# Attention's P times V in fp32, with V and a block of ones as one stationary operand of 64 columns

## What was changed

P stays in fp32 and is written once, in one of four buffers. V is kept in fp32 beside 32 columns of ones for each head (`v_ones`), and this operand of 64 columns is now the stationary one, with P moving in up to 512 columns; the two heads of a pair go to output rows 0 to 63 and 64 to 127. The output has features and row sums on partitions and queries on columns, the way that the output product wants it. So the row sums are inverted on 32 partitions at a time over 512 columns (`invert`), and multiplied in (`divide`). The move of the turned maximum goes from VectorE to ScalarE, and `turn_m` now stands before the next head's scores.

```diff
-        v_high = region(TAIL_W + 5 * TT * D, TT * H * VW // 2).bitcast(F16).rearrange("p (t h d) -> p t h d", t=TT, h=H)
-        v_low16 = hs_flat[:, 0:TT * D].rearrange("p (t h d) -> p t h d", t=TT, h=H)
-        e32 = (region(TAIL_W + 2 * TT * D, PCOLS), qu_flat.bitcast(F32)[:, 0:PCOLS])
-        p16 = [h32_flat[:, n * (PCOLS // 2):(n + 1) * (PCOLS // 2)].bitcast(F16) for n in range(3)] \
-            + [ea_flat[:, 4 * K - PCOLS // 2:4 * K].bitcast(F16)]
-        p_hi, p_lo = p16[0:2], p16[2:4]
+        v_ones = region(0, 2 * TT * D).rearrange("p (t h s d) -> p t h s d", t=TT, h=H, s=2)
+        e32 = (region(TAIL_W + 2 * TT * D, PCOLS), qu_flat.bitcast(F32)[:, 0:PCOLS], h32_flat[:, 0:PCOLS],
+               region(TAIL_W + 5 * TT * D, PCOLS))
...
-            set_m(0)
-            set_m(1)
+                pool.tensor_tensor(att_t[:, g, :, 1], att32[g % 2].rearrange("p (i t) -> p i t", i=TT), att_t[:, g, :, 0],
+                                   ALU.subtract).then_inc(att_low, 1)
+
             for h in range(H):
-                if h + 2 < H:
-                    set_m(h + 2)
-                low_p(h)
-                if h >= 7 and h % 4 == 3:
-                    att_rest((h - 7) // 4)
+                set_m(h)
+                if h >= 8 and h % 4 == 0:
+                    att_rest(h // 4 - 2)
+            att_rest(HG - 2)
...
             def exps(h, g):
                 a, b = P_SPAN[g]
-                src = ps_all[:, a:b]
                 act.wait_ge(st_mm, 2 * h + g + 1)
-                if h >= 2:
-                    act.wait_ge((p_low_first, p_low_rest)[g], h - 1)
-                act.activation(e32[h % 2][:, a:b], src, ACT.Exp, bias=aw[:, 68:69], scale=aw[:, 67:68]).then_inc(e_set, 1)
-                if h >= 2:
-                    act.wait_ge(pv_mm, h - 1)
-                act.activation(p_hi[h % 2][:, a:b], src, ACT.Exp, bias=aw[:, 68:69], scale=aw[:, 67:68]).then_inc(p_high, 1)
+                if h >= 4:
+                    act.wait_ge(pv_mm, h // 2 - 1)
+                act.activation(e32[h % 4][:, a:b], ps_all[:, a:b], ACT.Exp, bias=aw[:, 68:69], scale=aw[:, 67:68]).then_inc(e_set, 1)
+
+            def keep_m(h):
+                act.wait_ge(m_turned, h + 1)
+                act.activation(qa_rows(h, slice(96, P)), S_BANK[2][96:P, :].bitcast(F16)[:, K:2 * K], ACT.Copy).then_inc(m_kept, 1)
 
             def att_halves(g):
-                act.wait_ge(att_set, 4 * (g + 1))
-                act.activation(att16[:, g, :, 0], att32[g % 2], ACT.Copy).then_inc(att_high, 1)
-
+                act.wait_ge(att_set, 2 * (g + 1))
+                act.activation(att_t[:, g, :, 0], att32[g % 2].rearrange("p (i t) -> p i t", i=TT), ACT.Copy).then_inc(att_high, 1)
...
+            def invert(pair):
+                dve.wait_ge(pv_mm, pair + 1)
+                if pair >= 2:
+                    dve.wait_ge(att_set, pair - 1)
+                for k in range(2):
+                    ins = dve.reciprocal(sum_r[pair % 2][64 * k:64 * k + HD], PV_BANK[pair % 2][64 * k + HD:64 * k + 2 * HD, :])
+                ins.then_inc(att_rsum, 1)
+
+            def divide(pair):
+                dve.wait_ge(att_rsum, pair + 1)
+                if pair >= 4:
+                    dve.wait_ge(att_high, pair // 2 - 1)
+                    dve.wait_ge(att_low, pair // 2 - 1)
                 for k in range(2):
...
+                    ins = dve.tensor_tensor(att32[pair // 2 % 2][at:at + HD], PV_BANK[pair % 2][64 * k:64 * k + HD, :],
+                                            sum_r[pair % 2][64 * k:64 * k + HD], ALU.mult)
+                ins.then_inc(att_set, 1)
...
-            low_v(TT - 1)
+            dve.wait_ge(v_set_act, 2)
+            copy_v(TT - 1)
             for h in range(H):
-                if h + 1 < H:
-                    keep_m(h + 1)
-                low_p(h)
                 if h + 2 < H:
                     for k in range(4):
                         s_maximum(h + 2, k)
-                if 3 <= h < H - 1 and h % 2 == 1:
-                    normal((h - 3) // 2)
-                if h == H - 2:
-                    normal(H // 2 - 2)
-            normal(H // 2 - 1)
+                if h >= 4 and h % 2 == 0:
+                    invert(h // 2 - 2)
+                    divide(h // 2 - 2)
+            for pair in range(H // 2 - 2, H // 2):
+                invert(pair)
+                divide(pair)
...
-            def pv(h):
-                if h == 0:
-                    pe.wait_ge(v_high_set, TT)
-                    pe.wait_ge(v_low_set, TT)
-                pe.wait_ge(p_low_first, h + 1)
-                pe.wait_ge(p_low_rest, h + 1)
-                pair = h // 2
-                if pair >= 2 and h % 2 == 0:
-                    pe.wait_ge(att_set, 2 * (pair - 1))
-                for i in range(TT):
-                    o = PV_BANK[pair % 2][:, ((h % 2) * TT + i) * VW:((h % 2) * TT + i) * VW + HD + 1]
-                    for b in range(i + 1):
-                        at = P_AT[b] + (i - b) * P
-                        hi, lo = p_hi[h % 2][:, at:at + P], p_lo[h % 2][:, at:at + P]
-                        mm(o, hi, v_high[:, b, h, 0:HD + 1], b == 0, False, skip_group_check=True)
-                        mm(o[:, 0:HD], hi, v_low16[:, b, h], False, False, skip_group_check=True)
-                        ins = mm(o, lo, v_high[:, b, h, 0:HD + 1], False, b == i, skip_group_check=True)
-                ins.then_inc(pv_mm, 1)
+            def pv(pair, half):
+                if pair == 0 and half == 0:
+                    pe.wait_ge(v_set_act, 2)
+                    pe.wait_ge(v_set_dve, 2)
+                    pe.wait_ge(v_ones_set, 1)
+                if half == 0:
+                    pe.wait_ge(e_set, 4 * pair + 4)
+                    if pair >= 2:
+                        pe.wait_ge(att_set, pair - 1)
+                for b in ((0, 3), (1, 2))[half]:
+                    for k in range(2):
+                        h = 2 * pair + k
+                        ins = mm(PV_BANK[pair % 2][64 * k:64 * k + 64, b * P:K], v_ones[:, b, h].rearrange("p s d -> p (s d)"),
+                                 e32[h % 4][:, P_AT[b]:P_AT[b] + K - b * P],
+                                 b == 0, b == TT - 2, skip_group_check=True, tile_position=(0, 64 * k))
+                if half == 1:
+                    ins.then_inc(pv_mm, 1)
...
             def attention_out(g):
-                pe.wait_ge(att_in[g], 16)
+                pe.wait_ge(att_high, g + 1)
+                if g < HG - 1:
+                    pe.wait_ge(att_low, g + 1)
+                else:
+                    pe.wait_ge(last_att_low, 1)
...
+            pe.wait_ge(v_set_act, 2)
             for h in range(H):
-                if h == 0:
-                    pe.wait_ge(v_high_set, TT - 1)
-                    pe.wait_ge(v_low_set, TT - 1)
                 st_product(h)
+                if h + 1 < H:
+                    turn_m(h + 1)
                 if h + 2 < H:
                     for k in range(3):
                         s_product(h + 2, k)
-                if h + 1 < H:
-                    turn_m(h + 1)
-                if h >= 1:
-                    pv(h - 1)
+                if h >= 2:
+                    pv(h // 2 - 1, h % 2)
                 if h + 2 < H:
                     s_product(h + 2, 3)
-            pe.wait_ge(att_set, H - 2)
-            attention_out(0)
-            pv(H - 1)
-            for g in range(1, HG):
+            pv(H // 2 - 1, 0)
+            pv(H // 2 - 1, 1)
+            pe.wait_ge(att_set, H // 2 - 1)
+            for g in range(HG):
                 attention_out(g)
```

More of the change, by code:

```diff
@@ L81 @@
 S_R = 2.0 ** 12
-VW = HD + 2
 PCOLS = 1280
@@ L162, in slot_kernel @@
         hwh = region(0, 12 * K).bitcast(F16).rearrange("p (a q t) -> p a q t", a=2, q=12)
-        att_t = region(0, 4 * GU).bitcast(F16).rearrange("p (g i a t) -> p g i a t", g=HG, i=TT, a=2)
-        att16 = region(4 * GU, 4 * GU).bitcast(F16).rearrange("p (g i a d) -> p g i a d", g=HG, i=TT, a=2)
-        att32 = [region((8 + n) * GU, GU).rearrange("p (i d) -> p i d", i=TT) for n in range(2)]
+        ATT_AT = 2 * TT * D
+        att_t = region(ATT_AT, 4 * GU).bitcast(F16).rearrange("p (g i a t) -> p g i a t", g=HG, i=TT, a=2)
+        att32 = [hs[:, :, :, :].rearrange("p a c k -> p (a c k)").bitcast(F32)[:, n * K:(n + 1) * K] for n in range(2)]
+        sum_r = [hs[:, :, :, :].rearrange("p a c k -> p (a c k)").bitcast(F32)[:, n * K:(n + 1) * K] for n in (2, 3)]
         TAIL_W = TAIL_UNITS * GU
@@ L252, in tail_src @@
             return w[j * P:(j + 1) * P, bass.ds((g - first) * D, D)] if k < 3 else w[j * P:(j + 1) * P, :]
-        TAIL_SET = 6
+        TAIL_SET = 5
         SWAP = (2, 6)
@@ L261, in slot_kernel @@
             sem(n) for n in ("s_mm", "s_max", "m_set", "m_turned", "m_kept"))
-        st_mm, e_set, p_high, p_low_first, pv_mm, att_set, att_high, att_low = (
```

(94 more changed lines are left out.)

## What the kernel has to compute

```python
def _L0_attn_ref(x, w_qkv, w_out, q_norm_w, k_norm_w):
    ...
    q = _rmsnorm(_rope(q), q_norm_w)
    k = _rmsnorm(_rope(k), k_norm_w)
    scale = 1.0 / np.sqrt(D)
    attn = jnp.einsum('bqhd,bkhd->bhqk', q, k) * scale
    causal = jnp.tril(jnp.ones((T, T), dtype=bool))
    attn = jnp.where(causal[None, None], attn, -jnp.inf)
    attn = jax.nn.softmax(attn, axis=-1)
    out = jnp.einsum('bhqk,bkhd->bqhd', attn, v).reshape(B, T, C)
    return out @ w_out.T
```

## Where the time went without the edit

| | |
|---|---|
| time, median of 3 runs | 1533.22 us (1532.66 to 1534.22) |
| the profiled execution | 1533.24 us, span 1531.4 us |
| busy over the span | PE 97%, DVE 57%, ACT 39%, POOL 10% |
| busy from 1356 to 1437 us (81 us) | PE 59.7, DVE 55.2, ACT 54.9, POOL 36.6 us; granted clock 0.83 |
| exps of one head (four ACT instructions) | 777, 769, 989, 996 ns |
| 56 fp32 matmuls of 512 columns from 5.78 us | 24.47 us |

### Profiler output for the unedited kernel

How to read it: one execution, slowest core, us unless ns; L and a number is a source line. 1 busy time by engine, 2 the same in 40 slices (tenths; PEclk the granted TensorE clock), 3 DMA queues, 4 the chain that set the end, 5 groups by cost and what they waited for, 6 DMA issues and landing times.

```text
span 1531.4 us, 23893 instructions
## 1 busy us (share of the span) xinstructions
PE 1485.2 (97%) x7382; PEld 690.1 (45%) x7382; DVE 876.9 (57%) x1866; ACT 594.3 (39%) x1129; POOL 156.1 (10%) x296
## 2 busy tenths in 40 slices
PE   9999999999999999999999999999999999887799
PEld 5444444444444444444444444444444444445443
DVE  2487887777535555554555356666665563666543
ACT  1845454444222444443232123444433321467431
POOL 0111111111000000000000000000000020444400
PEclk9999999999999999999999999999999999998999
DMA  8266666655334333321112323333321212000100
GB/s 317 78 184 184 190 190 169 153 155 148 113 96 97 110 96 98 108 89 55 48 49 75 103 76 96 102 103 96 103 89 52 92 42 76 1 1 9 22 1 28
DMA packets 150320, 149.13 MB, mean 97 GB/s; under 512 B 87680, under 2 KB 87936, under 8 KB 150272
## 3 DMA queue, kind: packets, MB, share of 16 engines
q1 hardware_dynamic: 150000, 147.46, 33.4%
q0 software_dynamic: 272, 1.05, 0.2%
HBM read 105.48 MB, written 25.17 MB: 85 GB/s over the span
## 4 chain that ended last, share of the span: by engine, by line
PE 84%; DVE 7%; ACT 3%; POOL 2%; issue 2%; DMA 0%; DVEq 0%; POOLq 0%; ACTq 0%
PE banks L1415 83%; DVE aw L1288 1%; POOL ea L588 1%; POOL ea L605 1%; ACT qu L634 0%; PE banks L1649 0%; DVE ea L1080 0%; DVE ea L1169 0%; DVE pn L920 0%; ACT ea L670 0%; PE banks L1685 0%; PE banks L1418 0%; ACT ea L664 0%; DVE rb L1052 0%; ACT pn L658 0%
## 5 line engine op out<-in xcount | busy, mean ns | idle before, releaser
L1415 PE MATMUL banks<-qu,pt 128*128 128x512 f16 x2304 | 529.4, 379 | 5.9 <-DVE qu L1071 3.4
L1415 PE MATMUL banks<-ah,pn 128*128 128x512 f16 x2304 | 528.8, 379 | 2.4 <-DVE ah L1100 2.3
L1415 PEld LDWEIGHTS banks<-qu,pt 128*128 128x128 f16 x2304 | 224.6, 98 | 280.4 <-DVE ea L1080 5.4
L1415 PEld LDWEIGHTS banks<-ah,pn 128*128 (+1 forms) x2304 | 223.2, 98 | 280.2 <-issue 14.9
L714 ACT ACTIVATE ea<-banks,st 128x512 f32<-128x512 f32 x192 | 149.2, 777 | 506.9 <-DVE st L1090 506.9
L1100 DVE SCALAR_TENSOR_TENSOR ah<-ea,st,ah 128x512 f16<-128x512 f32 x192 | 144.3, 752 | 151.6 <-ACT ah L719 151.6
L1088 DVE TENSOR_REDUCE st<-banks 128x1 f32<-128x512 f32 x192 | 132.6, 691 | 109.5 <-PE banks L1415 109.5
L719 ACT ACTIVATE ah<-ea,st 128x512 f16<-128x512 f32 x192 | 138.6, 722 | 81.6 <-DVE st L1098 81.6
L1415 PE MATMUL banks<-pn 128*128 128x512 f16 (+1 forms) x608 | 163.3, 425 | 2.2 <-DVE pn L920 1.0
L1103 DVE SCALAR_TENSOR_TENSOR acc<-ea,st,acc 128x512 f32<-128x512 f32 x192 | 143.2, 746 | 0.0
L1415 PE MATMUL banks<-hs,wr 128*128 128x512 f16 x576 | 129.2, 379 | 0.2
(11 more groups left out here) (235 smaller groups left out, 1078.2 us busy)
## 6 DMA issues: line engine op xcount, KB each, us to landing
pt<-pt_scratch SPq DMA_DIRECT2D x128, 256.0 KB, 2.6
wr<-weight_units SPq DMA_DIRECT2D x84, 256.0 KB, 2.6
cx<-in_ctx SPq DMA_DIRECT2D x64, 256.0 KB, 2.9
pt_scratch<-pt SPq DMA_DIRECT2D x64, 256.0 KB, 2.9
weight_units<-wr SPq DMA_DIRECT2D x28, 256.0 KB, 2.9
cx<-in_wqkv_t SPq DMA_DIRECT2D x24, 256.0 KB, 2.7
cx<-in_w_t SPq DMA_DIRECT2D x24, 256.0 KB, 2.7
cx<-in_w SPq DMA_DIRECT2D x24, 256.0 KB, 2.7
```

The lines of the kernel that those rows point to most:

```text
L1415: return pe.matmul(o, w, r, start=start, stop=stop, **kw)
```

## A guess before measuring

VectorE was to become the bound: heads 2 to 6 to 1382.4 us, plus 63.3 (pairs), 14.5 (maxima), 7.8 (gaps), 2.5 (end) gave 1470.5, 22.7 us later; less 1.5 for V's low half. Forecast 1554 us, range 1541 to 1568.

## On the chip

The kernel now needs 2.3% more time.

The changed kernel takes 1568.20 us (median of 4 runs, 1567.61 to 1569.61) against 1533.72 us for the kernel before (median of 4 runs, one more than in the table of before), a ratio of 1.0228 (95% interval 1.0215 to 1.0241): 34.5 us slower. The profiled execution has a span of 1565.9 us, where it was 1531.4.

A forecast was written before the change was run, and what follows sets the result against it.

The forecast's parts named there:

- The main cause: VectorE, attention stage: two 32x512 reciprocals a pair replace one of 128x8; with eight maxima 11.2 us against 9.7, becoming the bound.
- A reciprocal costs 6.1 ns a column, 3.3 us for 512.: VectorE inversion: from 161 ns for 1 column and 252 for 16, 6.1 ns each further column, about 3.3 us for 512.
- A pair costs VectorE 7.9 us for inversion and division.: VectorE, each pair: two reciprocals of 3.3 us and two multiplications of 0.69 us, 7.9 us; eight pairs 63.3 us.
- Heads ahead of the first reciprocal take 3.8 us each.: Attention stage, heads 2 to 6: about 3.8 us each from 1363.4 us, reaching 1382.4.
- One gap of 1.95 us a pair, because the turn stands ahead of the next scores.: VectorE idles once a pair, from the maxima's end over GpSimd's steps and the turn to fresh scores; four gaps, 7.8 us.
- TensorE's part stays small, and it has no place in the sum.: TensorE, attention stage: its fp32 products were taken as small, about 1.1 us a head.
- 1.1 us a head for the products, even without overlap of the column tiles.: TensorE: an fp32 matmul of 512 columns every 0.44 us, so a head's 1280 columns cost about 1.1 us.
- What follows the stage stays as it is.: Behind the attention stage: no added time was forecast; the stage's end moves from 1447.8 to 1470.5 us, 22.7 us later.
- V's low half: Dropping V's low half was forecast to return some 1.5 us.
- The strongest case against the forecast: VectorE: a 512-column reciprocal streams in about 0.7 us, the ring at 3.8 us a head sets the stage; about 1514 us.

## Afterwards

### Why the direction was right and the size too small

The main cause is the one forecast. The row sums came out on partitions, one value for each of 512 query columns, so VectorE inverts 32 rows of 512 columns for each of the 16 heads, and a reciprocal goes column by column at 3.36 us for 512. With the 16 reciprocals replaced by an instruction of 0.69 us the changed kernel took 1522.5 us in place of 1568.2, and was faster than the kernel before, 1532.7 us beside that run. With only these reciprocals added to the kernel before, that one took 1577.8 us. One reciprocal over both heads of a pair, 8 in place of 16, took 1540.9 us.

The time was forecast as 1554 us, with a range to 1568; it came out at 1568.2. The step that failed is the one that left TensorE out of the sum: VectorE waited for it twice in each of the four pairs that still have maxima of two heads behind them, 16.6 us in all where 7.8 us were forecast, because half of P times V stands ahead of a score product and because TensorE runs that stretch at half clock. Point by point:

- *A reciprocal costs 6.1 ns a column, 3.3 us for 512.* Right. The estimate came from two instructions of 1 and 16 columns, and the measured 3355 ns is (3355 - 161) / 511 = 6.25 ns a column, where a maximum costs about 1.1 ns (692 ns for 512 columns and 281 for 128: 411 / 384). The Trainium skill, page "VectorE: DVE Perf Modes", section "First, the fixed hardware budget", says that the reciprocal is an iterated divide on two slices of VectorE's pipe "with a repeat count of 8". The measured cost fits an instruction that takes several steps for each column, though it is not eight times that of a plain one: it is 4.9 times 688 ns.
- *A pair costs VectorE 7.9 us for inversion and division.* Slightly short: 8.17 us, from one pair's start to the next at the end of the stage, 2.1 us over eight pairs.
- *Heads ahead of the first reciprocal take 3.8 us each.* Right: head 1's maxima ended at 1361.4, those of head 6 at 1380.4, 19.0 us for five heads. So the stage without wide reciprocals in it does run faster than the 4.84 us a head of before. The forecast gave no working for its 3.8, and it hit a mean: a head took 3.43 us without P times V in it and 4.01 with it.
- *One gap of 1.95 us a pair, because the turn stands ahead of the next scores.* The mechanism was right, the term a little small: the four gaps were 2.2 to 2.4 us, 9.2 us in all, 1.4 more than forecast. With the cheap instruction in the reciprocals' place, and TensorE at full clock, they were 1.75 to 1.93 us, so what exceeds the forecast goes with the lower clock. With the turn moved behind three score products that gap was gone, the other one grew to 2.8 to 3.2 us, and the kernel took 1560.0 us.
- *TensorE's part stays small, and it has no place in the sum.* This is the step that failed. The fourth score product of each head stands behind half a pair's P times V, so its maximum waited 1.6 to 2.0 us in every pair, four times, 7.3 us that the sum lacked. With that score product put first the wait was gone and the kernel took 1557.9 us, 10.3 us less. The wait was that long because TensorE stood idle for some 6.5 us while VectorE inverted, and started again at half clock: half a pair's P times V took 2.15 us there, and 1.23 us ahead of the first reciprocal. The granted clock was 0.79 from 1380 to 1452 us; with the reciprocals replaced it was 1.00 from 1380 to 1430 us, and the same wait was 0.49 us. By that, some 2 of the 7.3 us are the order alone and 5.4 come with the lower clock, an estimate, as no run changed the clock alone. The Trainium skill, page "TensorE: Matmul & The Clock Gate", section "What's actually happening", says that the lower clock of 1.2 GHz is the default and activity lifts it to 2.4; the trace agrees, with 0.61 us for the four transposes behind each idle stretch of 6.5 us and 0.40 us for the same four later in the pair.
- *1.1 us a head for the products, even without overlap of the column tiles.* The number came close, 1.23 us at full clock, for wrong reasons that cancelled. The rows of 56 fp32 matmuls in 24.47 us are two rows for each matmul of the program: P times V has 16 products of 512 columns and 32 rows of that shape (16, 8 and 8 by the buffer that they read), and the 56 rows themselves are the kernel's first 28 products. So one fp32 product of 512 columns takes about 0.87 us, not 0.44, and 1280 columns in series would be 2.2 us a head. What made up for it is the overlap: the two heads' rows start 0.01 us apart and the pair costs as one. The Trainium skill, page "TensorE: Matmul & The Clock Gate", section "Part 3: Packing small matmuls — row/col tiling", says that matmuls on different tiles of the array run at the same time; the trace agrees for these two column tiles of 64.
- *What follows the stage stays as it is.* Nearly: from the first sum behind the stage to the end of the span it was 85.4 us after and 83.6 before. The first twelve matmuls of the expert layer ran at half clock, 4.45 in place of 2.76 us. In the kernel with the score product put first the twelve take 2.76 us again, so this part hangs on where TensorE's clock stands at that moment.

The sum, with what each term missed: pairs 2.1, first gaps 1.4, second gaps 7.3, the maxima with their small steps 1.3, the clock behind the stage 1.7, less 0.5 us for an earlier start (2.0 us where 1.5 were forecast for V's low half, which is no longer made): 13.3 of the 14.2 us between 1554 and 1568.2.

The strongest case against the forecast was that a wide reciprocal streams in 0.7 us, which would give 1514 us. With an instruction of 0.69 us in its place the kernel took 1522.5, so the path to the other side was read right but 8 us too far: a pair took 8.6 to 8.8 us there and not 7.6, and the output products of all four groups stand behind the last pair, so that the end of the stage waits 4.5 us for TensorE.

### What to carry to other kernels

Before a layout is turned, count the columns of every VectorE instruction that the new layout needs: time goes by columns, whatever the number of rows (3349 ns for 128 rows, 3355 for 32), and a reciprocal costs 6.25 ns for each. If it can't be kept narrow, one instruction should cover all rows that need it. When VectorE becomes the bound, the order of TensorE's instructions begins to matter: whatever feeds the bound engine goes first. And a TensorE that waits for the bound engine can come back slower: here it ran at half clock behind each idle stretch of 6.5 us, just when its next products were awaited.

### What the runs showed of the hardware that was not expected

An fp32 matmul stands in the trace as two rows, each 0.44 us for 512 columns at full clock; counted as one matmul each they make it look twice as fast as it is. Two column tiles of 64 in fp32 ran side by side at either clock. And of VectorE's 3.1 us of idle time a pair only 1.4 could be filled: with 6.7 us more work for each pair the kernel before got 5.3 us longer a pair in its loop (14.98 against 9.7), 45.2 us in all.
